# Differential attention with transposed scores: four heads at once in row or column groups of the array

## The chip, the cores and the metric

The kernel runs on one core of a Trainium2 chip. The metric is the device time of one execution in microseconds. The engines of the core are PE (matrix multiplication, with PEld for its weight loads), DVE (vector), ACT (scalar functions), POOL and SP (which here issues DMAs). PE writes to PSUM, eight banks of 512 f32 per partition; the other engines work between SBUF and PSUM, POOL in SBUF alone.

## The reference

A two-layer network on `x` of shape 2 x 256 x 512. Six stages add to `x` one after the other: cross attention over 4096 keys, a state-space mixer, a ternary feed-forward layer, an attention over the memory, differential attention, and a feed-forward layer with 4-bit weights. The fifth is the one that changes:

```
q, k: 32 heads of 16 (two per head pair), v: 16 heads of 32, T = S = 256
q = q * 16 ** -0.5
attn = nan_to_num(einsum('bhtd,bhsd->bhts', q, k))
attn = softmax(attn + causal)                       # causal: -inf above the diagonal
lam = exp(sum(lq1 * lk1)) - exp(sum(lq2 * lk2)) + LAMBDA_INIT
attn = attn.reshape(B, 16, 2, T, S)
attn = attn[:, :, 0] - lam * attn[:, :, 1]
out = einsum('bhts,bhsd->bhtd', attn, v)
out = out * rsqrt(mean(out * out, -1) + 1e-05) * g * (1 - LAMBDA_INIT)
return out.reshape(B, T, 512) @ Wo.T
```

## The kernel before

Each stage is a block with one instruction list per engine, written out by hand; the lists are tied together by semaphores (`wait_ge`, `then_inc`), and a barrier of all engines ends each block. So the order on an engine is the order in which the code emits, and stages don't overlap, apart from DMA loads that SP issues ahead.

The stage of interest is `diff_attention_stage`. `diff_project` normalises `x`, turns it, and makes Q and K with channels on the partitions (a pair of heads is 32 partitions, four pairs are a chunk of 128) and V with tokens on the partitions. K is kept twice, `KTS[0]` with the odd halves of each pair set to zero and `KTS[1]` with the even ones, so that a matmul over the 32 rows of a pair gives one head's scores. `diff_scores` runs over 48 units. A unit is one query tile of 128 and either two pairs with 128 keys (first query tile) or one pair with 256 keys (second), so always 512 score columns in one PSUM bank. PE makes the scores (L2093), DVE applies the causal bound (L2164) and takes the row maximum (L2170), ACT takes the exponential per head with the maximum as bias and the row sum accumulated (L2136), DVE inverts the sums and combines the two heads of the pair (L2176 to L2195), PE turns the result (L2103), ACT places it in SBUF (L2144), and PE multiplies with V (L2113). PE emits for each step the scores of the next unit, the turn of the unit before and the product of the one before that. `diff_out` takes the root mean square per head, scales, turns the result by 128x128 blocks (L2276), multiplies with `wo` (L2285) and adds to `x` (L2263). While the stage runs, SP loads the packed weights of the next stage (`packed.load`).

Other lines that the prediction uses: L1988, the projections; L656, L670, L695, L708 and L718, matmuls of the cross attention, of which L708 and L718 use four column groups (`tile_position=(0, 32 * j)`); L505, a maximum over four PSUM banks there; L537, a reciprocal; L1525, a product over 2048 columns in the ternary layer; L1783, a cast of 2048 columns on ACT.

Of the kernel before, what the change touches and what calls it, by code (L numbers as in the profile page):

```python
# [1916 lines left out]
FMAX = float(np.finfo(np.float32).max)  # L1917


def diff_attention_stage(k, a, packed):  # L1920

    nc = k.nc
    names = ("wq", "wk", "wv", "wo")
    loaded = k.sem("diff_loaded")
    with ExitStack() as ctx:
        w = {n: k.sb(ctx, "d_" + n, [P, DC, D]) for n in names}
        w |= {n: k.sb(ctx, n, [P, DHW]) for n in ("lq1", "lk1", "lq2", "lk2")}
        w["subln"] = k.sb(ctx, "subln", [P, DV])
        QT_ = k.sb(ctx, "dQ", [P, DC, TOKENS])
        KTS = [k.sb(ctx, f"dK{i}", [P, DC, TOKENS]) for i in range(2)]  # L1930
        V = k.sb(ctx, "dV", [P, TILES, D])
        O = k.sb(ctx, "dO", [P, TILES, D])
        neg_lam = k.sb(ctx, "neg_lam", [P, 1])
        diff_project(k, a, w, loaded, QT_, KTS, V, neg_lam)
        diff_scores(k, QT_, KTS, V, O, neg_lam, packed)
        diff_out(k, w, O)


def diff_project(k, a, w, loaded, Q, KTS, V, neg_lam):
# [5 lines left out]
    parity_set = k.sem("parity_set")  # L1945
    lam_chain = k.sem("lam_chain")
    lam_exp = k.sem("lam_exp")
    with ExitStack() as ctx:
        parity = k.sb(ctx, "parity", [P, 2])
        ramp = k.sb(ctx, "ramp", [P, 2], mybir.dt.int32)  # L1950
        junk = k.sb(ctx, "lam_junk", [P, DHW])
        dots = k.sb(ctx, "dots", [P, 2])
        exps = k.sb(ctx, "lam_exps", [P, 2])

# [14 lines left out]
        @block.gpsimd  # L1969
        def _(pool):  # L1970
            nc.gpsimd.iota(ramp[:, :], [[0, 2]], base=0, channel_multiplier=1).then_inc(parity_set, 1)  # L1971
# [20 lines left out]
        def _(act):  # L1992
            act.wait_ge(lam_chain, 2)
            nc.scalar.activation(exps[:, :], dots[:, :], ACT.Exp).then_inc(lam_exp, 1)
            act.wait_ge(parity_set, 3)
            for m in range(DC):
                act.wait_ge(proj_taken[0], DC + m + 1)
                nc.scalar.activation(KTS[1][:, m, :], ps[:, DC + m, :], ACT.Copy, scale=parity[:, 1:2]).then_inc(proj_taken[1], 1)
# [5 lines left out]
        def _(dve):  # L2004
            dve.wait_ge(parity_set, 1)

            nc.vector.tensor_scalar(ramp[:, :], ramp[:, :], DHW, None, ALU.bitwise_and).then_inc(parity_set, 1)
            dve.wait_ge(parity_set, 2)
            nc.vector.tensor_scalar(parity[:, 0:1], ramp[:, 0:1], -1.0 / DHW, 1.0, ALU.mult, ALU.add)
            nc.vector.tensor_scalar(parity[:, 1:2], ramp[:, 1:2], 1.0 / DHW, None, ALU.mult).then_inc(parity_set, 1)  # L2010
            dve.wait_ge(parity_set, 3)
            step = Chain(dve, lam_chain)
            dve.wait_ge(loaded, 16 * len(w))
            for i in range(2):
                step(nc.vector.tensor_tensor_reduce(junk[:, :], w[f"lq{i + 1}"][:, :], w[f"lk{i + 1}"][:, :], 1.0, 0.0,
                                                    ALU.mult, ALU.add, dots[:, i:i + 1]))
            dve.wait_ge(lam_exp, 1)

            step(nc.vector.tensor_scalar(neg_lam[:, :], exps[:, 1:2], exps[:, 0:1], -LAMBDA_INIT,
                                         ALU.subtract, ALU.add))  # L2020
            for m in range(DC):
                dve.wait_ge(proj_ready, m + 1)
                nc.vector.tensor_scalar(Q[:, m, :], ps[:, m, :], float(DHW) ** -0.5, None, ALU.mult).then_inc(proj_taken[0], 1)
            for m in range(DC):
                dve.wait_ge(proj_ready, DC + m + 1)
                nc.vector.tensor_scalar(KTS[0][:, m, :], ps[:, DC + m, :], parity[:, 0:1], None, ALU.mult).then_inc(proj_taken[0], 1)


def diff_scores(k, Q, KTS, V, O, neg_lam, packed):
# [5 lines left out]
    per = P // DV  # L2035
    units = [(b, q, heads) for b in range(BATCH) for h in range(DH) if h // per % 2 == 0
             for q, heads in ((0, (h, h + per)), (1, (h,)), (1, (h + per,)))]
    caps_zero = k.sem("caps_zero")
    caps_set = k.sem("caps_set")
    scored = k.sem("d_scored")  # L2040
    capped = k.sem("d_capped")
    peaked = k.sem("d_peaked")
    exped = k.sem("d_exped")
    inv_chain = k.sem("d_inv_chain")
    combined = k.sem("d_combined")
    turned = k.sem("d_turned")
    placed = k.sem("d_placed")
    summed = k.sem("d_summed")
    copied = k.sem("d_copied")

    def pairs(q):

        return (2, P) if q == 0 else (1, SEQ)

    with ExitStack() as ctx:
        CAP = k.sb(ctx, "CAP", [P, QT, BANK])
        SC = k.sb(ctx, "dSC", [P, 2, BANK])
        NM = k.sb(ctx, "dNM", [P, len(units), 4])
        SM = k.sb(ctx, "dSM", [P, len(units), 4])
        A = k.sb(ctx, "dA", [P, 2, SEQ])  # L2060
        B = k.sb(ctx, "dB", [P, 2, SEQ])
        AT = k.sb(ctx, "dAT", [P, 2, SEQ])
        block = ctx.enter_context(nc.Block())

# [5 lines left out]
        @block.gpsimd  # L2070
        def _(pool):
            nc.gpsimd.memset(CAP[:, :, :], FMAX).then_inc(caps_zero, 1)
            pool.wait_ge(caps_zero, 1)
            for q in range(QT):
                n, keys = pairs(q)
                view = CAP[:, q, :].rearrange("p (n s) -> p n s", s=keys)

                nc.gpsimd.affine_select(out=view, in_=view, compare_op=ALU.is_ge, fill=-FMAX, base=q * P,
                                        pattern=[[0, 2 * n], [-1, keys]], channel_multiplier=1).then_inc(caps_set, 1)

        @block.tensor
        def _(pe):
            def scores(u):
                b, q, heads = units[u]
                keys = pairs(q)[1]
                if u >= 2:
                    pe.wait_ge(capped, u - 1)
                t = b * QT + q
                for p, h in enumerate(heads):
                    rows = slice(h % per * DV, (h % per + 1) * DV)  # L2090
                    for i in range(2):
                        col = (2 * p + i) * keys
                        mm = nc.tensor.matmul(ps[:, u % 2, col:col + keys], Q[rows, h // per, t * P:(t + 1) * P],  # L2093
                                              KTS[i][rows, h // per, b * SEQ:b * SEQ + keys],
                                              start=True, stop=True, tile_position=(rows.start, 0))
                mm.then_inc(scored, 1)

            def turn(u):
                pe.wait_ge(combined, u + 1)
                if u >= 2:  # L2100
                    pe.wait_ge(placed, u - 1)
                for i in range(2):
                    mm = nc.tensor.transpose(ps[:, 2 + u % 2, i * P:(i + 1) * P], A[:, u % 2, i * P:(i + 1) * P],  # L2103
                                             k.ident[:, :])
                mm.then_inc(turned, 1)

            def weigh(u):
                b, q, heads = units[u]
                pe.wait_ge(placed, u + 1)
                for i in range(2):  # L2110

                    pair, kt = (heads[i], 0) if q == 0 else (heads[0], i)
                    mm = nc.tensor.matmul(ps[:, 4 + b * QT + q, pair * DV:(pair + 1) * DV], AT[:, u % 2, i * P:(i + 1) * P],  # L2113
                                          V[:, b * QT + kt, pair * DV:(pair + 1) * DV],
                                          start=kt == 0, stop=kt == q)
                mm.then_inc(summed, 1)


            scores(0)
# [445 lines left out]
```

## Time and profile before

| | |
|---|---|
| median of three runs | 1503.4 us (1501.36 to 1507.11) |
| profiled execution | 1505.76 us, of which the span of the program 1503.8 |
| mean granted TensorE clock | 0.864 of 2.4 GHz |
| busy: PE, DVE, ACT, POOL | 84%, 62%, 42%, 28% of the span |

The profile is of one execution. Times are microseconds, unless marked ns. A busy share is the part of the span in which the engine's own instructions ran. [...]

### The profile page before, as it was taken

The numbers are of one execution on the slowest core, as the hardware profiler recorded it, in microseconds if no ns is written. First come the engines' busy times: TensorE is split into PE (matmuls) and PEld (weight loads), VectorE is DVE, ScalarE is ACT, GpSimd is POOL, SyncE is SP. The second block draws the span as 40 slices with busy tenths as digits, with TensorE's granted clock in tenths as the row PEclk, the third lists the DMA queues.
The fourth block names the chain that finished last, engine by engine and source line by source line (L and its number), as shares of the span: only waits on it lengthen the run. The fifth ranks groups of instructions, "written<-read, shape, count | busy, mean of one in ns | idle before, by whom it ended". The sixth has DMA issues, their size and how long they took to land. (4 is left out here: it accounts for less than half of the span.)

```text
span 1503.8 us, 23720 instructions
## 1 busy us (share of the span) xinstructions
PE 1264.2 (84%) x7538; PEld 744.8 (50%) x7538; DVE 934.9 (62%) x1583; ACT 628.0 (42%) x979; POOL 421.2 (28%) x216
## 2 busy tenths in 40 slices
PE   1799989999899984988865664999988899968998
PEld 0245544455454542445432233888863577754443
DVE  3977767677677724847654664667661477776552
ACT  1066656666565653533220524346531345530001
POOL 3367867678586670035000001000000000000000
PEclk9999999999999996985677887999988755557999
DMA  9644545445442116222000003554431500000000
GB/s 225 183 151 144 176 132 176 133 146 176 124 149 56 43 29 253 84 71 97 29 0 28 1 1 142 195 195 166 168 116 54 231 1 1 1 1 0 0 1 28
DMA packets 78016, 146.74 MB, mean 98 GB/s; under 512 B 10736, under 2 KB 48624, under 8 KB 72304
## 3 DMA queue, kind: packets, MB, share of 16 engines
q1 hardware_dynamic: 75568, 144.33, 29.4%
q10 hardware_dynamic: 2368, 1.31, 0.5%
q8 instruction: 54, 0.88, 0.3%
q14 instruction: 26, 0.21, 0.0%
HBM read 115.72 MB, written 1.05 MB: 78 GB/s over the span
## 5 line engine op out<-in xcount | busy, mean ns | idle before, releaser
L515 DVE TENSOR_REDUCE MX<-ps 128x512 f32 x448 | 293.5, 689 | 115.2 <-PE ps L670 93.7
L438 POOL TENSOR_TENSOR PS<-PR 128x1024 f32<-128x1024 f32 x128 | 302.2, 2376 | 136.0 <-ACT PR L577 114.0
L577 ACT ACTIVATE PR<-ps 128x1024 f32<-128x1024 f32 x256 | 251.9, 1023 | 145.1 <-PE ps L695 121.7
L670 PE MATMUL ps<-KST,QST 96*128 96x512 bf16 (+1 forms) x448 | 162.1, 392 | 26.3 <-issue 9.2
L695 PE MATMUL ps<-QST,KST 128*128 (+1 forms) x1024 | 161.9, 277 | 3.2 <-ACT PR L577 2.6
L708 PE MATMUL ps<-PR,V 128*32 128x256 f32 x2048 | 137.6, 386 | 0.0
L695 PEld LDWEIGHTS ps<-QST,KST 128*128 (+1 forms) x1024 | 99.4, 99 | 51.4 <-issue 10.3
L2093 PE MATMUL ps<-dK,dQ 32*128 32x128 f32 (+1 forms) x256 | 96.3, 539 | 2.0 <-DVE dSC L2164 1.1
L1783 ACT CAST HIGH<-RAW 128x2048 fp32r<-128x2048 f32 x31 | 59.3, 1911 | 84.2 <-PE ps L1729 48.8
L670 PEld LDWEIGHTS ps<-KST,QST 96*128 (+1 forms) x448 | 44.1, 98 | 89.9 <-issue 54.4
L708 PEld LDWEIGHTS ps<-PR,V 128*32 128x32 f32 x2048 | 54.5, 109 | 64.5 <-issue 36.0
L1848 DVE TENSOR_TENSOR LOW<-RAW,HIGH 128x2048 fp32r<-128x2048 f32 x31 | 71.1, 2292 | 24.0 <-ACT HIGH L1783 24.0
L718 PE MATMUL ps<-PS,ones 128*32 128x256 f32 x1024 | 81.2, 384 | 1.1 <-POOL PS L438 0.9
L2457 PE MATMUL ps<-UT,GUW 128*128 128x512 f32 x176 | 78.7, 602 | 1.9 <-PEq L104 1.9
L2093 PEld LDWEIGHTS ps<-dK,dQ 32*128 32x128 f32 x256 | 63.7, 313 | 12.1 <-issue 2.1
L2136 ACT ACTIVATE dSC<-dSC,dNM 128x128 f32<-128x128 f32 (+1 forms) x128 | 56.9, 445 | 25.8 <-DVE dNM L2170 25.8
L2164 DVE SCALAR_TENSOR_TENSOR dSC<-ps,CAP 128x512 f32<-128x512 f32 x48 | 33.2, 692 | 50.8 <-PE ps L2093 34.5
L1690 POOL CAST HIGH<-RAW 128x2048 fp32r<-128x2048 f32 x1 | 1.9, 1890 | 217.6 <-DMA RAW<-in_mem_t 217.6
L1971 POOL IOTA ramp<- 128x2 int32 x1 | 0.1, 135 | 207.5 <-POOLq L104 207.5
L2457 PEld LDWEIGHTS ps<-UT,GUW 128*128 128x128 f32 x176 | 34.0, 194 | 44.7 <-issue 44.7
L1729 PE MATMUL ps<-HIGH,UH 128*128 128x512 f32 x128 | 50.7, 396 | 3.9 <-DVEq L1842 2.2
L2394 POOL IOTA lane<- 128x1 int32 x1 | 0.1, 133 | 190.5 <-SPq L104 190.5
(315 smaller groups left out, 2234.3 us busy)
## 6 DMA issues: line engine op xcount, KB each, us to landing
KF<-in_ctx_t SPq DMA_DIRECT2D x32, 512.0 KB, 3.7
V<-in_ctx_v SPq DMA_DIRECT2D x64, 256.0 KB, 2.9
RAW<-in_mem_t SPq DMA_DIRECT2D x16, 1024.0 KB, 4.8
RAW<-in_mem SPq DMA_DIRECT2D x16, 1024.0 KB, 4.8
KST<-KHI SPq DMA_DIRECT2D x252, 64.0 KB, 2.0
ABS<-in_ternary SPq DMA_DIRECT2D x24, 512.0 KB, 4.4
KST<-KMID SPq DMA_DIRECT2D x128, 64.0 KB, 2.2
XN<-in_ternary SPq DMA_DIRECT2D x12, 512.0 KB, 3.3
```

The costliest lines, as they stand in the source:

```text
L438: nc.gpsimd.tensor_tensor(PS[:, i, :], PR[:, 2 * (i % 2), :], PR[:, 2 * (i % 2) + 1, :], ALU.add)\
L515: nc.vector.reduce_max(MX[:, j, q, bass.ds(2 * it + blk, 1)], ps[:, ROW_BANK[n], :], AX_X).then_inc(row_maxed, 1)
L577: nc.scalar.activation(PR[:, i % 4, :].rearrange("p (a n) -> p a n", a=2), ps[:, 2 * (i % 2):2 * (i % 2) + 2, :], ACT.Exp).then_inc(probs_ ...
L670: mm = nc.tensor.matmul(ps[:, bank, :], QST[0:SPLIT, bass.ds(g, 1), j, q * P:(q + 1) * P].rearrange("p g t -> p (g t)"), kst[0:SPLIT, j, b ...
L695: mm = nc.tensor.matmul(out, kst[:, j, bass.ds((it * 8 + i) * P, P)], QST[:, bass.ds(g, 1), j, :].rearrange("p g t -> p (g t)"), start=Tru ...
L708: mm = nc.tensor.matmul(ps[XD * j:XD * (j + 1), SUMS, 0:SEQ], V[:, i // 4, i % 4, XD * j:XD * (j + 1)], PR[:, i % 4, j * SEQ:(j + 1) * SEQ ...
L718: mm = nc.tensor.matmul(ps[XD * j:XD * (j + 1), SUMS, SEQ:2 * SEQ], ones[:, :], PS[:, i, j * SEQ:(j + 1) * SEQ], start=False, stop=False, ...
L1783: nc.scalar.copy(HIGH[:, slot, :, :], RAW[:, slot, :, :]).then_inc(high_done, 1)
L1848: nc.vector.tensor_tensor(LOW[:, slot, :, :], RAW[:, slot, :, :], HIGH[:, slot, :, :].bitcast(F32), ALU.subtract).then_inc(low_done, 1)
L2093: mm = nc.tensor.matmul(ps[:, u % 2, col:col + keys], Q[rows, h // per, t * P:(t + 1) * P], KTS[i][rows, h // per, b * SEQ:b * SEQ + keys] ...
L2136: last = nc.scalar.activation(SC[:, u % 2, cols], SC[:, u % 2, cols], ACT.Exp, bias=NM[:, u, i:i + 1], accum_out=SM[:, u, i:i + 1])
L2457: mm = nc.tensor.matmul(ps[:, 2 * (m % 2) + half, :], W[:, m, col:col + P], k.UT[:, g, :], start=g == 0, stop=g == DC - 1)
```

## The change

The scores are made a second time in the other direction, and the stage is laid out anew over 12 units; a unit is now a query tile and either two chunks with 128 keys or one chunk with 256 keys, for all four pairs of a chunk, each pair in a bank of its own.

- `row_scores` puts a causal table `below` (0 or -3e38, bf16) into four banks with an identity as weights and adds the scores of the four pairs, one pair in each of the four row groups of the array (`tile_position=(j * DV, 0)`). DVE takes the negated row maxima over the four banks at once (`peak`). The scores themselves are not used further. `split_peaks` bounds the maxima and splits them into two fp32r parts, PE turns those (`turn_peaks`), and ACT places them in `MT` (`place_peaks`).
- `scores` makes keys x queries: K as weights, Q moving, four row groups into banks 0 to 3. The maxima are added by one more matmul per pair, with a selection table `pick` as weights and `MT` moving. ACT takes one exponential over the four banks (`exps`), DVE bounds it by 1 and multiplies by a 0/1 table (`keep`).
- `use` multiplies with V as weights (32 columns) and the exponentials moving, the four pairs in four column groups (`tile_position=(0, j * DV)`); the sums come from further matmuls with a table that has a single column of ones. The results have channels on the partitions, so nothing is turned.
- The sums are inverted, multiplied by 1 or by minus lambda (`share`), spread over the partitions by a matmul with a table, and multiplied on (`mix`). The squares are summed per pair and their inverse root is spread again by matmuls (`gather_squares`, `spread_norm`). `project` multiplies with `wo` in the same block; `diff_out` and its block are gone.
- The tables are made by POOL in the block of `diff_project`. The two copies of K are one tensor `KP`; buffers of `wq`, `wk`, `wv`, `k.U` and `k.UT` are used again.

Its core (the lines taken away are those of `diff_scores` and `diff_out` as printed above):

```diff
...
+    units = [(b, q, chunks) for b in range(BATCH) for c in range(0, DC, 2)
+             for q, chunks in ((0, (c, c + 1)), (1, (c,)), (1, (c + 1,)))]
...
+            def row_scores(u):
+                b, q, chunks = units[u]
+                keys = (P, SEQ)[q]
+                t = b * QT + q
+                if u >= 2:
+                    pe.wait_ge(peaked, u - 1)
+                for j in range(heads):
+                    nc.tensor.matmul(ps[:, 4 * (u % 2) + j, :], k.identb[:, :], tables.below[:, q, :],
+                                     start=True, stop=False, skip_group_check=True)
+                for n, c in enumerate(chunks):
+                    for j in range(heads):
+                        mm = nc.tensor.matmul(ps[:, 4 * (u % 2) + j, 2 * n * keys:2 * (n + 1) * keys],
+                                              Q[place(j), c, t * P:(t + 1) * P], KP[place(j), c, :, b * SEQ:b * SEQ + keys],
+                                              start=False, stop=True, tile_position=(j * DV, 0), skip_group_check=True)
+                mm.then_inc(row_scored, 1)
...
+            def turn_peaks(b):
+                pe.wait_ge(peaked, N - 1 + b)
+                pe.wait_ge(peak_split, b + 1)
...
             def scores(u):
...
+                pe.wait_ge(peak_placed, b + 1)
+                if u:
+                    pe.wait_ge(exped, u)
+                col = 0
+                for c in chunks:
                     for i in range(2):
+                        for kt in range(q + 1):
+                            for j in range(heads):
+                                key = (b * QT + kt) * P
+                                nc.tensor.matmul(ps[:, j, col:col + P], KP[place(j), c, i, key:key + P],
+                                                 Q[place(j), c, t * P:(t + 1) * P], start=col == 0, stop=False,
+                                                 tile_position=(j * DV, 0), skip_group_check=True)
+                            col += P
+                for n, c in enumerate(chunks):
+                    for j in range(heads):
+                        peaks = MT[place(j), b, :, q * P:(q + 1) * P]
+                        out = ps[:, j, :]
+                        if q:
+                            peaks = peaks.unsqueeze(2).broadcast_to([DV, 2, QT, P])
+                            out = out.rearrange("p (i t s) -> p i t s", t=QT, s=P)
+                        else:
+                            out = out[:, n * SEQ:(n + 1) * SEQ].rearrange("p (i s) -> p i s", s=P)
+                        mm = nc.tensor.matmul(out, tables.pick[place(j), c, :], peaks, start=False, stop=True,
+                                              tile_position=(j * DV, 0), skip_group_check=True)
...
+            def use(u):
+                b, q, chunks = units[u]
+                if q == 0 and b * DC + chunks[0] >= 2:
+                    pe.wait_ge(taken, b * DC + chunks[0])
+                pe.wait_ge(kept, u + 1)
+                P4 = PT[u % 2]
+                for n, c in enumerate(chunks):
+                    for kt in range(q + 1):
+                        for j in range(heads):
+                            h = c * heads + j
+                            if q:
+                                moving = P4[:, j, :].rearrange("p (i t s) -> p i t s", t=QT, s=P)[:, :, kt, :]
+                            else:
+                                moving = P4[:, j, n * SEQ:(n + 1) * SEQ].rearrange("p (i s) -> p i s", s=P)
+                            out = ps[place(j), 4 + c % 2, :].rearrange("p (i s) -> p i s", s=SEQ)
+                            nc.tensor.matmul(out[:, :, q * P:(q + 1) * P], V[:, b * QT + kt, h * DV:(h + 1) * DV], moving,
+                                             start=q == 0, stop=False, tile_position=(0, j * DV), skip_group_check=True)
+                for n, c in enumerate(chunks):
+                    for i in range(2):
+                        row = DV - 1 - (2 * c + i)
+                        for kt in range(q + 1):
+                            col = (i * QT + kt) * P if q else (2 * n + i) * P
+                            for j in range(heads):
+                                mm = nc.tensor.matmul(ps[place(j), SUMS_AT[b], q * P:(q + 1) * P],
+                                                      tables.one_column[:, row:row + DV], P4[:, j, col:col + P],
+                                                      start=q == 0 and c == 0 and i == 0, stop=False,
+                                                      tile_position=(0, j * DV), skip_group_check=True)
+                mm.then_inc(used, 1)
...
+            def spread_inverse(b, c):
+                n = b * DC + c
+                pe.wait_ge(inverse_ready, b + 1)
+                if b == 0 and c:
+                    pe.wait_ge(weighted, n)
...
+            for u in range(N):
+                row_scores(u)
+            turn_peaks(0)
             scores(0)
+            turn_peaks(1)
+            for u in range(N):
+                if u + 1 < N:
                     scores(u + 1)
+                use(u)
+                if 0 <= u - N // 2 - 1 < DC:
+                    spread_inverse(0, u - N // 2 - 1)
+            for c in range(DC):
+                spread_inverse(1, c)
+            gather_squares(0)
+            spread_norm(0)
+            gather_squares(1)
+            pe.wait_ge(weighted, BATCH * DC)
+            project(0)
+            spread_norm(1)
+            for t in range(1, TILES):
+                project(t)
...
+            for b in range(BATCH):
+                for u in range(b * N // 2, (b + 1) * N // 2):
                     peak(u)
+                split_peaks(b)
+            for u in range(N):
+                keep(u)
+                if u == N // 2:
+                    invert_sums(0)
+                if u >= N - DC:
+                    mix(0, u - (N - DC))
+            invert_sums(1)
+            invert_norm(0)
+            for c in range(DC):
+                mix(1, c)
+            norm(0)
+            invert_norm(1)
+            norm(1)
...
```

The last two parts are the order on PE and on DVE. On ACT the order is `place_peaks(0)`, the exponentials of the 12 units with `place_peaks(1)` after the first, the copies `take` of finished results and three `square` among them, then `take(1, 3)`, `square(0, 3)`, `root(0)`, four `square` of the second half of the tokens and `root(1)`.

## Rows read from the trace of the kernel before

**Rows 1.** The page: busy time, and tenths in 40 slices of the span.
```profile
span 1503.8 us, 23720 instructions
...
PE 1264.2 (84%) x7538; PEld 744.8 (50%) x7538; DVE 934.9 (62%) x1583; ACT 628.0 (42%) x979; POOL 421.2 (28%) x216
...
PE   1799989999899984988865664999988899968998
...
PEclk9999999999999996985677887999988755557999
```

**Rows 2.** Timeline, ends of the stage: start, us, engine line, [idle before].
```profile
1179.87 1.99 PE L2093 MATMUL ps<-dK,dQ 32*128 32x128 f32 x12 [0.93 <-PEq L1948]
...
1342.22 2.48 DVE L2211 COPY dO<-ps 128x512 f32<-128x512 f32 x4 [2.33 <-PE ps L2113]
...
1371.43 0.69 DVE L2263 TENSOR_TENSOR X<-X,ps 128x512 f32<-128x512 f32 x1 [2.74 <-PE ps L2285]
```

**Rows 3.** Timeline of PE alone in the middle of `diff_scores`.
```profile
1243.05 0.69 PE L2103 MATMUL ps<-ident,dA 128*128 128x128 f32 x2
1243.53 0.90 PE L2113 MATMUL ps<-dV,dAT 128*128 128x32 f32 x4
1244.36 2.07 PE L2093 MATMUL ps<-dK,dQ 32*128 32x256 f32 x4
1246.36 0.69 PE L2103 MATMUL ps<-ident,dA 128*128 128x128 f32 x2
...
1247.67 2.07 PE L2093 MATMUL ps<-dK,dQ 32*128 32x128 f32 x8
```

**Rows 4.** Table of stretches: length, busy by engine (count), PEclk, DMA share, GB/s.
```profile
823.00:840.00 17.00, 12.20 (x57) 4.91 (x55) 5.34 (x8) 11.13 (x14) 0.00 (x0) 0.99 0.00 0
741.00:754.00 13.00, 9.86 (x44) 3.03 (x40) 11.54 (x17) 0.00 (x0) 0.00 (x0) 1.00 0.00 1
...
1184.50:1340.00 155.50, 151.22 (x519) 119.26 (x519) 116.34 (x317) 77.95 (x300) 0.00 (x0) 0.50 0.11 47
669.00:741.00 72.00, 61.56 (x168) 37.74 (x168) 50.43 (x160) 22.54 (x28) 29.78 (x22) 0.50 0.20 66
1020.00:1060.00 40.00, 40.00 (x203) 33.65 (x202) 28.05 (x26) 23.86 (x40) 0.00 (x0) 1.00 0.44 157
```

**Rows 5.** Timeline of the last third of the projections, at full clock.
```profile
1165.05 13.90 PE L1988 MATMUL ps<-d_wv,UT 128*128 128x512 f32 x32
```

**Rows 6.** Timeline of PE alone in the cross attention, with four column groups.
```profile
302.08 0.60 PE L670 MATMUL ps<-KST,QST 96*128 x2
302.60 1.07 PE L708 MATMUL ps<-PR,V 128*32 128x256 f32 x16
303.49 0.61 PE L718 MATMUL ps<-PS,ones 128*32 128x256 f32 x8
304.04 0.39 PE L670 MATMUL ps<-KST,QST 96*128 x1
```

**Rows 7.** Groups by form, POOL: count | busy us, mean ns | idle before.
```profile
L2078 POOL TENSOR_SCALAR_AFFINE_SELECT CAP<-CAP 128x512 f32<-128x512 f32 x2 | 1.2, 626 | 0.1
L2072 POOL MEMSET CAP<- 128x1024 f32 x1 | 1.0, 957 | 49.2 <-POOLq L1948 49.2
```

**Rows 8.** Groups by form, DVE, and the last two of ACT.
```profile
L505 DVE TENSOR_REDUCE MX<-ps 128x4 f32<-128x2048 f32 x16 | 35.4, 2282 | 22.1 <-PE ps L656 21.8 <-PE ps L660 0.3
...
L1525 DVE SCALAR_TENSOR_TENSOR H<-H,h_rinv,lnw 128x2048 f32<-128x2048 f32 x4 | 9.4, 2352 | 0.1
...
L2184 DVE TENSOR_SCALAR dSM<-dSM,neg_lam 128x1 f32<-128x1 f32 x32 | 6.5, 204 | 0.1
...
L537 DVE RECIPROCAL OT<-OT 128x256 f32<-128x256 f32 x1 | 1.8, 1753 | 27.9 <-ACT OT L611 27.9
...
L539 DVE TENSOR_TENSOR OT<-OT 128x256 f32<-128x256 f32 x1 | 0.4, 426 | 0.0
...
L1783 ACT CAST HIGH<-RAW 128x2048 fp32r<-128x2048 f32 x31 | 59.3, 1911 | 84.2 <-PE ps L1729 48.8 <-PE ps L1750 35.4
L2144 ACT COPY dAT<-ps 128x256 f32<-128x256 f32 x48 | 17.9, 372 | 56.5 <-PE ps L2103 56.5
```

More of the change, by code:

```diff
@@ L2068, in _ @@
             packed.load(sp)
[L2070 to L2079, printed above, removed]
@@ L2146, in _, with take @@
-            for u in range(len(units) + 1):
-                if u < len(units):
-                    exps(u)
-                if u >= 1:
-                    place(u - 1)
+                act.wait_ge(scored, u + 1)
+                if u >= 2:
+                    act.wait_ge(used, u - 1)
+                nc.scalar.activation(PT[u % 2][:, :, :], ps[:, 0:heads, :], ACT.Exp).then_inc(exped, 1)
+            def take(b, c):
+                act.wait_ge(used, whole_at[b, c] + 1)
+                nc.scalar.copy(OS[b][:, c, :], ps[:, 4 + c % 2, :]).then_inc(taken, 1)
@@ new lines, in _ @@
+            place_peaks(0)
+            for u in range(N):
+                exps(u)
+                if u == 0:
+                    place_peaks(1)
+                for (b, c), at in whole_at.items():
+                    if at == u - 1:
+                        take(b, c)
+                if u >= N - 3:
+                    square(0, u - (N - 3))
+            take(1, DC - 1)
+            square(0, DC - 1)
+            root(0)
+            for c in range(DC):
+                square(1, c)
+            root(1)
@@ new lines, in split_peaks @@
+            def split_peaks(b):
+                dve.wait_ge(peaked, N // 2 * (b + 1))
+                bound(nc.vector.tensor_scalar(MX[:, b, :, :, :], MX[:, b, :, :, :], -FMAX, FMAX, ALU.max, ALU.min))
+                for i in range(2):
+                    slots = tables.slots[:, b, :, i, :].rearrange("p q (j s) -> p q j s", s=DV)
+                    high = slots[:, :, :, 0:DC]
+                    bound(nc.vector.tensor_copy(high.bitcast(F32R), MX[:, b, :, :, i::2]))
+                    last = nc.vector.tensor_tensor(slots[:, :, :, DC:2 * DC].bitcast(F32R), MX[:, b, :, :, i::2], high,
+                                                   ALU.subtract)
+                last.then_inc(peak_split, 1)
@@ new lines, in invert_norm, with norm @@
+            def invert_norm(b):
+                dve.wait_ge(rooted, b + 1)
+                nc.vector.reciprocal(ROOT[:, b, :], ROOT[:, b, :]).then_inc(norm_ready, 1)
+            def norm(b):
+                dve.wait_ge(mixed, DC * (b + 1))
+                dve.wait_ge(norm_spread, b + 1)
+                for half in range(2):
+                    chunks = slice(2 * half, 2 * half + 2)
+                    nc.vector.scalar_tensor_tensor(OT[:, chunks, rows_of(b)], U[:, chunks, rows_of(b)], w["subln"][:, :],
+                                                   ps[:, NORM_AT[b][half], :].rearrange("p (c s) -> p c s", s=SEQ),
+                                                   ALU.mult, ALU.mult).then_inc(normed, 1)
@@ L2537, in lay_out @@
         a["lq" + i], a["lk" + i] = row(g["L1_attn_lambda_q" + i]), row(g["L1_attn_lambda_k" + i])
-    a["subln"] = row(g["L1_attn_subln_weight"])
+    a["subln"] = np.tile(g["L1_attn_subln_weight"], P // DV).reshape(P, 1)
     def packed(w):
```

400 lines of the change are left out of this document (205 added, 195 removed).

## The prediction, made before the changed kernel ran

> **What bounds the kernel now.** I read the page's busy shares and slices first [rows 1]: PE is busy for 84% of a 1503.8 us span, and the granted clock falls to 5 tenths in four slices where the changed code runs. The stages follow each other behind barriers, so what this stage loses or gains moves everything after it. The timeline gives the stage's ends [rows 2]: its first score starts at 1179.87 and its last addition ends at 1371.43 + 0.69 = 1372.12, so **192.3 us** are at stake. The scores, up to the copies at 1342.22, take 162 of them, `diff_out` the rest.
>
> Inside, one unit is one head pair (48 units), and the timeline of PE shows a unit every 3.31 us, 1243.05 to 1246.36 [rows 3]: transposes 0.69, value products 0.90, scores 2.07, end on end. The reader is to see that PE is the bound, and why: an f32 matmul makes two passes, so four matmuls of 128 columns are eight records; a record uses 32 of the array's 128 rows, one after the other, and takes 2.07 less some 0.35 of drain by eight, 0.213 us, for 128 columns. [...] By the table of stretches [rows 4] the clock is 0.50 from 1184.5 to 1340 with PE 97% busy. Another such stretch is 669 to 741 (0.50 at 85% busy), while 741 to 754 and 823 to 840 have 1.00 and 0.99 at 76% and 72%. So busy time alone doesn't bring the clock; in both slow stretches many matmuls use only 16 or 32 rows.
>
> **Prices.** At 2.4 GHz one f32 pass of 512 columns is 13.90 / 32 = 0.43 us [rows 5], so 256 columns 0.215 and 128 columns 0.107. The cross attention already puts four f32 matmuls of 128x32 weights side by side in the four column groups: 16 records of 256 columns end after 1.07 us, 8 after 0.61 [rows 6]. Eight more cost 0.46, two rounds of about 0.215, so four run in the time of one. A bf16 pass of 512 columns costs 0.60 less 0.39, 0.21 us [rows 6]; an fp32r pass about the same (203 records in 40 us with some short ones among them [rows 4]). No row shows four *row* groups side by side. Bounds: as in the column groups (4 for 1), or one after the other, as in [rows 3]. I take the first, as the nearest row with four tiles of one array; the second is a rival.
>
> **What goes.** All of the 192.3 us: cap, row maximum, four to eight small steps and two transposes per unit, the copies of O, the squares by head, 16 transposes and one barrier. POOL's `CAP` setup (1.0 + 1.2 us [rows 7]) goes too. The new tables take POOL seven memsets and ten selects of 256 to 1024 columns, by those rows some 12 us from 1130.5; the projections on PE run until 1179, so they are hidden by over 30 us, and cost those 12 if that cover were gone. Two 512-column DVE steps for `pick` (0.7 each) and four of 0.2 stand before the first evacuation of Q; DVE idles there for the weights. SP's queue is the same but for the shape of `subln`; nothing.
>
> **What comes, 1: row scores and maxima.** 12 units, each with four heads' banks. PE at full clock: four bf16 masks 0.86, two rounds of four f32 passes of 512 columns 0.86, two changes between tile shapes, 0.1 each: 1.9 us. DVE reduces 128x2048 from PSUM in 2.28 [rows 8], and two sets of four banks alternate, so DVE paces: first unit 2.1, eleven reductions 25.1, `split_peaks(0)` five small steps of about 0.2 [rows 8], then transposes 0.6, their placing 0.6 on ACT (256 columns take 0.37, L2144 [rows 8]) and handoffs 0.2, all ahead of `scores(0)`. **30 us.** PE's queue holds `scores(0)` behind `turn_peaks(0)`, and everything else behind that.
>
> **2: the main loop.** Per unit, at full clock: S, scores = 8 rounds x 0.107 + the maxima by `pick`, one round 0.215, + 0.3 to get in and drain = 1.4. E, one exponential of 128x2048 = 1.91 (the cast of that size [rows 8]) + 0.05. K, `keep`, 2.35 + 0.05 (L1525 [rows 8]). U, `use` = 16 passes of 256 columns in four rounds 0.86 + 32 of 128 in eight rounds 0.86 + 0.2 = 1.9. Scores of the next unit wait for the exponentials (banks 0 to 3 are single), `use(u)` stands behind `scores(u+1)` on PE, and `scores(u+2)` behind `use(u)`. So two units pass per S + E + K + U = 7.65: a period of **3.8**, against S + E = 3.35 and S + U = 3.3. That is the lower bound. Upper bound: 128-column rounds need a record every 27 ns, and the closest spacing that [rows 6] keep up is a round of 0.215 by four, 54 ns. At that, S and U each grow by 0.87, PE alone is then the bound, and the period 4.8. In the trace the tile's moving columns forced that pace, so nothing shows a limit there; I take the middle, **4.3**. Loop: 11 x 4.3 + 8.5 for the last = 55.8; `invert_sums(0)` on DVE (0.43, 1.75 and 0.43: L537 and L539 [rows 8]) delays `keep(7)` by about 1, and four `spread_inverse` on PE cost 0.85 each, half of it in the chain: + 3. **59 us**, bounds 52.7 and 66.6.
>
> **3: the tail,** from the last `use`, at 0.0. Sums inverted 2.7; eight spreading matmuls, 16 passes of 0.215, to 6.3; `gather_squares(0)` to 8.2; root 8.75; reciprocal 1.75, which stands ahead of `mix(1, ...)` on DVE, to 10.5; four mixes of 0.69 [rows 2] + 0.43 [rows 8] + waits = 1.22 to 15.4; square, gather to 16.6; root to 17.1, reciprocal to 18.9. Meanwhile `norm(0)` ends at 16.95, PE projects tile 0 to 20.5, spreads the second norm to 22.2, projects tiles 1 to 3 (3.44 each) to 32.6; last addition 33.4. PE is idle for over half of the first 17 us, so some of it runs at 1.2 GHz: PE parts on the path double, up to + 8.6. **37 us**, bounds 33.4 and 42.
>
> **Sum.** 30 + 59 + 37 = 126 in place of 192.3: 66 less. The profiled execution took 1505.8 (span and 2.0 around it), so 1439.6; it lies 2.4 above the median of the three runs, so **1437**. With all lower bounds 116 us, 1427; with all upper bounds of this case 139, 1450.
>
> [...] Between the column-group products and L670, whose 96 rows take the whole array, the trace has the next matmul at 304.04, before the 303.49 + 0.61 = 304.10 at which the former drain ends [rows 6]. [...]
>
> **The rivals.** *Issue-bound PE.* If short records can't follow each other faster than 1.07 / 16 = 67 ns [rows 6], with the drain counted in, 84 to 88 records per unit are 5.8 us: period 6.0, 19 us more on the loop, 1456. For: the loop issues four times the records of [rows 3] in the time. Against: that pace is set by the 256 columns. Chance 0.06. [...]
>
> *The clock stays low.* For: the stage has 0.50 now, and DVE and ACT leave PE gaps of a quarter. Against: four groups fill the array, and other stretches hold 1.00 at 72 to 76% busy [rows 4]. All at 1.2 GHz: row phase 12 x 3.7 + 2 = 46, loop 11 x 5.95 + 10.9 + 7.6 = 84, tail 42: 172, so 1483. In part: 1450 to 1483. Chance 0.12, three quarters of it below 1470.
>
> *Row groups don't overlap (the other side).* Then the four heads go one after the other, as all score matmuls do in [rows 3]. At full clock a row-score unit is 4.6 and S is 4.6: 57 + 87 + 37 = 181, 1492. But matmuls on 32 rows, one at a time, go with 0.50 in [rows 4]: unit 8.9, period 12.9, 109 + 167 + 42 = 318, 126 more than now: 1629. It ends slower as soon as over about a tenth of the stage is at the low clock, since only 11 of those 137 us are to spare. The change would then not do what its words say. Chance 0.09: 0.07 at the low clock, 0.02 at a clock high enough to come out about as before.
>
> **Numbers.** Forecast 1427 to 1450, chance 0.71; issue-bound 0.06; low clock 0.12; serial groups 0.09; 0.02 for a cause that I don't see and that leaves the time as it was. The range 1424 to 1470 holds 0.71 + 0.06 + 0.09 = 0.86, less a margin for the tail, whose waits I chained. Half a per cent, 7.5 us, is about what a measurement here can tell from no change. Faster by more: 0.71 + 0.06 + 0.12 = 0.89; slower 0.07; within 0.04.
>
> **What the new profile would show.** Four score records starting within a few tens of ns, then a step of 0.107 (right) or each 0.107 after the last (serial). Reductions of 2.28 end on end for 27 us. A loop of 3.8 to 4.8 per unit with PE waiting for `keep`. Granted clock near 1 from 1180 to 1260. A tail of 33 to 42 with two reciprocals of 1.75 on its path. I am wrong if the loop's period is over 6, if the clock stays at 0.5, or if the tail is over 50.

## The result

| | median | runs |
|---|---|---|
| before | 1505.26 us | 4 (1501.36 to 1507.9) |
| after | **1428.76 us** | 4 (1427.99 to 1429.63) |

The ratio is 0.950, with a 95% interval of 0.9473 to 0.9527: 76 us less. The forecast was 1437 with a range of 1424 to 1470.

The profile after begins, as before [rows 1], with the busy shares, the tenths of PE and the granted clock in 40 slices:

```profile
span 1426.6 us, 24464 instructions
...
PE 1187.7 (83%) x8247; PEld 673.1 (47%) x8250; DVE 879.4 (62%) x1312; ACT 580.9 (41%) x706; POOL 432.0 (30%) x231
...
PE   1889989898899997598885575499999698887998
...
PEclk9999999999999998799557887799999799999999
```

PE's busy share has hardly moved (84% to 83%). What went is the run of 5 to 7 tenths in the clock's slices after the middle of the span, where the changed stage stands.

The timeline of the stage: its first mask, the first transposed scores, and the last addition to `X`, against the ends in [rows 2].

```profile
1182.18 0.81 PE L2178 MATMUL ps<-below,identb 128*128 128x512 bf16 x3 [1.46 <-PEq L2010]
...
1211.30 1.17 PE L2209 MATMUL ps<-dQ,dK 32*128 32x128 f32 x32 [0.68 <-ACT dMT L2317]
...
1295.64 0.69 DVE L2437 TENSOR_TENSOR X<-X,ps 128x512 f32<-128x512 f32 x1 [2.75 <-PE ps L2287]
```

1295.64 + 0.69 - 1182.18 = 114.1 us, where 192.3 stood. That is 78.1 less, and the spans differ by 77.2, so the stage accounts for the whole. The three parts of it are 29.1 (to 1211.30), 52.6 (the loop, to the first step on its last sums at 1263.86) and 32.5.

The table of stretches for these three parts (length, busy time by engine with counts, granted clock, DMA share, GB/s), which answers to [rows 4]:

```profile
1182.00:1211.00 29.00, 25.22 (x177) 9.46 (x180) 26.60 (x17) 0.34 (x1) 0.00 (x0) 1.00 0.74 300
1211.00:1264.00 53.00, 44.26 (x1044) 33.13 (x1044) 36.15 (x30) 28.43 (x25) 0.00 (x0) 1.00 0.01 2
1264.00:1296.00 32.00, 26.55 (x80) 16.10 (x80) 14.99 (x21) 4.66 (x9) 0.00 (x0) 0.95 0.00 0
```

The granted clock is 1.00 where it was 0.50. The profile gives it as a share of full speed, and no run shows that speed itself: the prediction's 2.4 and 1.2 GHz stand for 1.00 and 0.50. In the first part DVE is busy for 26.6 of 29 us, in the second no engine is busy all the time (PE 84%, DVE 68%), so there a chain sets the pace.

The row phase, DVE's own timeline: six reductions, five small steps between, six more.

```profile
1184.13 13.54 DVE L2367 TENSOR_REDUCE dMX<-ps 128x16 f32<-128x2048 f32 x6 [16.36 <-PE ps L2182]
...
1198.58 13.54 DVE L2367 TENSOR_REDUCE dMX<-ps 128x16 f32<-128x2048 f32 x6
```

13.54 / 6 = 2.26 each, end on end. Now two units of the loop, timeline of all engines without the weight loads:

```profile
1222.24 2.29 DVE L2386 SCALAR_TENSOR_TENSOR d_wq<-d_wq,keep 128x2048 f32<-128x2048 f32 x1 [1.82 <-ACT d_wq L2323]
...
1222.35 1.17 PE L2209 MATMUL ps<-dQ,dK 32*128 32x128 f32 x32
...
1223.26 0.50 PE L2222 MATMUL ps<-dMT,pick 32*128 32x256 f32 x8
1223.81 1.88 ACT L2323 ACTIVATE dPT<-ps 128x2048 f32<-128x2048 f32 x1 [0.73 <-PE ps L2222]
...
1224.59 1.07 PE L2241 MATMUL ps<-d_wq,dV 128*32 128x256 f32 x16 [0.83 <-DVE d_wq L2386]
...
1225.47 1.06 PE L2249 MATMUL ps<-d_wq,one_column 128*32 128x128 f32 x32
1225.72 2.29 DVE L2386 SCALAR_TENSOR_TENSOR dPT<-dPT,keep 128x2048 f32<-128x2048 f32 x1 [1.18 <-ACT dPT L2323]
1226.46 1.17 PE L2209 MATMUL ps<-dQ,dK 32*128 32x128 f32 x32
...
1229.83 2.29 DVE L2386 SCALAR_TENSOR_TENSOR d_wq<-d_wq,keep 128x2048 f32<-128x2048 f32 x1 [1.82 <-ACT d_wq L2323]
```

The reader is to see the chain: scores 1222.35, exponential 1223.81 to 1225.69, `keep` from 1225.72. In every other unit PE waits 0.83 for `keep` before its value products (L2241), in the unit between some 0.3, and the next scores (L2209, 1226.46) stand behind those. Two units pass from 1222.24 to 1229.83: 7.59, a period of **3.79**. And 32 score records, two for each of 16 matmuls, end 1.17 after the first begins. The first four end after 0.39 and each four more add 0.11, so less a drain of about 0.28 it is 27 to 28 ns a record. That is a mean. The records overlap: the maxima start at 1223.26, 0.26 before the last score record ends. PE's timeline of these scores, of what has started by 1222.36 and of what has started by 1222.38:

```profile
1222.35 0.37 PE L2209 MATMUL ps<-dQ,dK 32*128 32x128 f32 x1
1222.35 0.39 PE L2209 MATMUL ps<-dQ,dK 32*128 32x128 f32 x4
```

So four records, one of each row group, start within about 0.02 us of each other, as the prediction said they would if the groups run side by side.

The tail, in order of time: sums inverted, inverse spread, squares gathered, first root inverted, norm applied, the four projections.

```profile
1263.86 0.42 DVE L2391 TENSOR_SCALAR dR<-ps 128x256 f32<-128x256 f32 x1 [1.01 <-PE ps L2249]
...
1266.52 3.72 PE L2261 MATMUL ps<-dR,spread 128*128 128x256 f32 x16 [2.72 <-DVE dR L2393]
...
1270.08 1.89 PE L2272 MATMUL ps<-slots,gather 128*128 128x256 f32 x8
...
1272.51 1.75 DVE L2407 RECIPROCAL d_root<-d_root 128x256 f32<-128x256 f32 x1 [6.04 <-ACT d_root L2337]
...
1278.36 1.40 DVE L2414 SCALAR_TENSOR_TENSOR UT<-U,subln,ps 128x512 f32<-128x512 f32 x2
...
1279.90 3.67 PE L2287 MATMUL ps<-d_wo,UT 128*128 128x512 f32 x8 [0.18 <-DVE UT L2414]
...
1285.14 10.46 PE L2287 MATMUL ps<-d_wo,UT 128*128 128x512 f32 x24
```

DVE stands idle for 6.04 ahead of L2407, since on PE the sum of the squares of the first half of the tokens (L2272) waits behind the spreading of the second half's inverse (L2261), and the root on ACT needs that sum.

### The profile page after: what moved, and what is told of

The parts are those of the page before. It is cut to its first block and busy times, and to the rows that moved or that the text cites. A ratio compares the mean times of both kernels' runs of the same rounds, so it can differ in the third digit from the quotient of the medians.

```text
span 1426.6 us, 24464 instructions
## 1 busy us (share of the span) xinstructions
PE 1187.7 (83%) x8247; PEld 673.1 (47%) x8250; DVE 879.4 (62%) x1312; ACT 580.9 (41%) x706; POOL 432.0 (30%) x231
## 5 line engine op out<-in xcount | busy, mean ns | idle before, releaser
L2608 PE MATMUL ps<-UT,GUW 128*128 128x512 f32 x176 | 77.2, 592 | 1.9 <-PEq L104 1.9
L2608 PEld LDWEIGHTS ps<-UT,GUW 128*128 128x128 f32 x176 | 33.4, 190 | 43.9 <-issue 43.9
L430 POOL TENSOR_TENSOR KMID<-KF,KHI 128x1024 bf16<-128x1024 f32 x25 | 53.2, 2128 | 0.0
L1750 PE MATMUL ps<-HIGH,PH 128*128 128x512 f32 x128 | 51.1, 400 | 0.2 <-DVE PL L1879 0.2
L1729 PE MATMUL ps<-HIGH,UL 128*128 128x512 f32 x128 | 50.9, 398 | 0.0
L1729 PE MATMUL ps<-LOW,UH 128*128 128x512 f32 x128 | 50.9, 397 | 0.0
L1750 PE MATMUL ps<-HIGH,PL 128*128 128x512 f32 x128 | 49.9, 390 | 0.0
```

The source lines that it names most:

```text
L1729: mm = nc.tensor.matmul(ps[:, slot * QT + q, :], u[:, c, t * P:(t + 1) * P], keys[:, slot, c, :], start=c == 0 and i == 0, stop=c == DC - ...
L1750: mm = nc.tensor.matmul(ps[:, 4 + b * QT + q, :], probs[:, slot, q, i * P:(i + 1) * P], values[:, slot, i, :], start=False, stop=False, sk ...
L2608: mm = nc.tensor.matmul(ps[:, 2 * (m % 2) + half, :], W[:, m, col:col + P], k.UT[:, g, :], start=g == 0, stop=g == DC - 1)
```

## The experiments

All were timed in several rounds beside the kernel before. Theory 1, the prediction's: four groups side by side give four matmuls for one, the loop is paced by half of S + E + K + U (scores, exponential, `keep`, `use`), the tail by one chain through DVE. The rivals were that the gain is the clock's alone, that PE's rate of issue sets the loop, and that PE's own queue sets the tail.

### Order in the row groups

```diff
-                for c in chunks: for i in range(2): for kt in range(q + 1): for j in range(heads):
+                for j in range(heads): for c in chunks: for i in range(2): for kt in range(q + 1):
                     nc.tensor.matmul(ps[:, j, col:col + P], KP[place(j), c, i, key:key + P], ...)
```

The same matmuls of `scores`, but all those of one pair ahead of those of the next.

> The changed kernel with one edit: in `scores` the pair (row group) is the outermost loop, so that four matmuls of one row group follow each other before the next group. Same instructions, same results. Theory 1 (the gain is four row groups side by side, and PE starts matmuls in program order): the eight rounds of 0.109 become some 29 steps of 0.109, S grows from 1.4 by 2.3 us, the loop is paced by S + E = 5.6 us instead of 3.8, 12 units cost 20 to 25 us, so about 1451 us, clock still near 1. Theory 2 (PE sorts waiting matmuls into free row groups by itself): no change, 1429. Theory 3 (narrow matmuls one at a time also bring the clock back to half): S 6.5, 1490 or more, granted clock near 0.5 in the loop.

Measured: 1450.69 us (1448.48 to 1458.84), ratio 0.963 [0.9586, 0.9675]. First PE's timeline of one unit at full clock, then two stretches of the loop:

```profile
1247.60 2.48 PE L2209 MATMUL ps<-dQ,dK 32*128 32x128 f32 x29
1249.82 0.39 PE L2222 MATMUL ps<-dMT,pick 32*128 32x256 f32 x3
1249.92 0.38 PE L2209 MATMUL ps<-dQ,dK 32*128 32x128 f32 x2
...
1250.58 1.07 PE L2241 MATMUL ps<-dPT,dV 128*32 128x256 f32 x16
```

```profile
1215.00:1236.00 21.00, 20.83 (x248) 16.62 (x246) 5.03 (x4) 6.33 (x5) 0.00 (x0) 0.63 0.01 2
1236.00:1285.00 49.00, 46.86 (x744) 37.76 (x744) 27.19 (x21) 19.50 (x18) 0.00 (x0) 0.97 0.01 2
```

S is 1250.58 - 1247.60 = 2.98 in place of 1.41 (1222.35 to 1223.76, the end of the maxima), about halfway to the 4.6 that the prediction worked out for one group after another. So the order of emission counted, though not alone: at 2.98 some of the next pair's records must have joined in. The maxima by `pick` (L2222, 1249.82) even start ahead of score records that stand before them in the program (1249.92). With U at 2.1, PE is now end on end, 5.1 per unit. The clock also fell, to 0.63 for 21 us in which PE was 99% busy with fewer groups abreast. But the second row has the same order at 0.97 for the next 49 us, at 96% busy, and the profile of the second set of runs of the changed kernel (below), with the groups innermost, has a short fall near the same place, at the second unit of the loop:

```profile
1212.00:1216.00 4.00, 3.17 (x51) 1.88 (x48) 2.82 (x2) 1.88 (x1) 0.00 (x0) 0.67 0.01 4
```

So it is not shown that the order lowered the clock. The number 1451 was met by luck. The expected 5.6 for the period (S + E, with S at 3.7) was too long, 5.1 was measured. The loop took 77.3 us in the profile in place of 52.6: 12 x 1.3 = 16 for the longer period, and most of the other 9 in the stretch at the lower clock, for which theory 1 had nothing.

### Order in the column groups

```diff
-                for n, c in enumerate(chunks): for kt in range(q + 1): for j in range(heads):
+                for j in range(heads): for n, c in enumerate(chunks): for kt in range(q + 1):
```

In both loops of `use`, the products with V and the sums.

> The changed kernel with one edit: in `use` the pair (column group) is the outermost loop, for the value products and for the sums. Same instructions, same results. Theory 1 (program order decides): `use` grows from 1.9 to some 6 us, PE alone paces the loop at 7.2 us instead of 3.8, so about 1429 + 40 = 1469 us. Theory 2 (PE sorts waiting matmuls into free column groups by itself): no change, 1429. With theory 3 (clock falls with one group at a time) 1510 or more.

Measured: 1435.64 us (1433.54 to 1440.31), ratio 0.9529 [0.9495, 0.9563]. PE's timeline of one unit:

```profile
1225.94 1.17 PE L2209 MATMUL ps<-dQ,dK 32*128 32x128 f32 x32
1226.86 0.49 PE L2222 MATMUL ps<-dMT,pick 32*128 32x512 f32 x4
1227.28 1.09 PE L2241 MATMUL ps<-dPT,dV 128*32 128x256 f32 x16
1228.17 2.44 PE L2249 MATMUL ps<-dPT,one_column 128*32 128x128 f32 x32
1230.54 1.17 PE L2209 MATMUL ps<-dQ,dK 32*128 32x128 f32 x32
```

1469 missed. The value products, four records of one pair in a row, take 1.09 as before; the sums, eight in a row, 2.44 in place of 1.06. With the starts of L2222 and L2209 above (1249.82 ahead of 1249.92) this reads as if matmuls of a free group start ahead of those queued for a busy one, far enough for four in a row (1.09) and not for eight (2.44); how far was not measured. PE is end on end at 1230.54 - 1225.94 = 4.60 a unit, 0.8 more than 3.79, some 9 us over the loop. The whole time rose by 7, but the intervals of the two ratios overlap, so this reading rests on the timeline.

### Full-height work in the kernel before

```diff
                 t = b * QT + q
+                for i in range(4):                  # 8 in the second
+                    nc.tensor.matmul(ps[:, u % 2, i % 4 * P:(i % 4 + 1) * P], k.identb[:, :], k.identb[:, :],
+                                     start=True, stop=True)
                 for p, h in enumerate(heads):
```

Four (then eight) bf16 products over all 128 rows ahead of the scores of each unit of `diff_scores`, their results overwritten.

> The kernel before with work added: ahead of each unit's scores PE makes four bf16 products of 128 columns of the identity with itself, on all 128 rows, into the bank that the scores then overwrite; nothing else changes. Theory A (the clock of 0.5 in that stage comes from matmuls that use 32 rows one at a time, and full-height work brings it back): granted clock rises towards 1, PE needs under 2.5 us per unit instead of 3.31, DVE and ACT then pace it at about 2.9, and the kernel is some 20 us FASTER than before, 1485, although it does more. Theory B (clock not decided by that): clock stays 0.5, PE needs 0.43 more per unit, 48 units, + 20 us: 1525.

> As the run with four, with eight added products per unit. Theory A: clock near 1, PE some 2.7 us per unit, 1485 to 1490. Theory B: clock 0.5, 0.85 more per unit, + 41 us: 1546. If four do not lift the clock and eight do, the amount of full-height work counts.

Measured: 1525.05 (1522.93 to 1525.5), ratio 1.0115 [1.0086, 1.0144], and 1545.77 (1542.14 to 1548.16), ratio 1.0244 [1.0209, 1.0279]. The stretch of `diff_scores` with eight:

```profile
1184.00:1340.00 156.00, 153.37 (x725) 122.29 (x723) 93.16 (x251) 62.14 (x240) 1.06 (x2) 0.52 0.13 54
```

The clock stayed at 0.52 (0.50 with four), and the work cost its time, so the gain couldn't be had in the old layout in this way. An estimate speaks against a gain of the clock's alone all the same. The table of stretches of the kernel before, for the whole stage:

```profile
1179.87:1372.12 192.25, 175.30 (x592) 132.54 (x592) 136.53 (x344) 80.82 (x306) 2.13 (x3) 0.55 0.11 46
```

DVE's own instructions fill 136.5 of the 192.3 us, and one DVE step was read at both clocks: in the kernel with the other order in the row groups, `keep` took 2.29 at a granted clock of 0.50 (at 1213.06) and 2.29 again at full clock (at 1235.90). If the others hold their time as `keep` does, the old layout at full clock would still need 136.5 us, and at least 22 of the 78 us belong to the new layout. How the other 56 divide between the clock and the four-for-one of the groups stays open, since no run had the one without the other; so does what brought the clock back.

### Smaller pieces

```diff
-                                nc.tensor.matmul(ps[:, j, col:col + P], KP[...], Q[place(j), c, t * P:(t + 1) * P], ...)
+                            for half in range(2): for j in range(heads):
+                                nc.tensor.matmul(ps[:, j, col:col + P // 2], KP[...], Q[place(j), c, at:at + P // 2], ...)
```

> The transposed scores of each unit are made in pieces of 64 moving columns in place of 128: twice the records and weight loads for the same columns, nothing else changed and nothing left out. Theory 1 (moving columns set the pace of four groups side by side, 0.107 for a round of 128): a round of 64 takes 0.053, S stays 1.4, the period 3.79, the time 1428. Theory 2 (a record, or its load of weights, needs some 27 ns of PE whatever its columns, which the rounds of 128 just reach): eight rounds of 0.107 more, S grows by 0.86, the period by half of it to 4.2, and the time by about 5 us, to 1433.

Measured: 1438.65 us (1435.57 to 1440.66), ratio 0.9567 [0.9547, 0.9588]. The timeline, scores on PE and their weight loads, the products that follow them, the next scores:

```profile
1227.88 1.91 PEld L2211 LDWEIGHTS ps<-dQ,dK 32*128 32x128 f32 x64 [0.44 <-issue]
1227.91 2.01 PE L2211 MATMUL ps<-dQ,dK 32*128 32x64 f32 x64 [0.20 <-ACT d_wq L2325]
...
1230.15 1.07 PE L2243 MATMUL ps<-d_wq,dV 128*32 128x256 f32 x16
...
1232.28 0.45 PE L2211 MATMUL ps<-dQ,dK 32*128 32x64 f32 x8 [0.19 <-ACT dPT L2325]
```

64 records take 2.01, less a drain of 0.27 again 27 ns each, with half the columns. So theory 2, and by columns the 128 of the changed kernel come to the same 27 ns (13.90 / 32 for 512 [rows 5], a quarter of that, and four groups). S is 2.24, PE end on end, the period 4.37. That is 0.58 more, 6 to 7 us in the loop. The loop as a whole took 62.3 us in place of 52.6, which is nearly all of the 9.9 by which the time rose. Most of the rest lies in its first two units, 5.4 and 6.3 from one exponential to the next, where the clock was low for a part:

```profile
1213.00:1225.00 12.00, 10.52 (x212) 8.34 (x209) 5.20 (x6) 4.23 (x3) 0.00 (x0) 0.72 0.01 1
```

In the last three units PE, which has no gaps left, also has the spreading products to do, and the step is 5.2. Whether the matmuls or their weight loads (also 64, in 1.91) set the 27 ns wasn't told apart.

### Shorter maxima

```diff
-    ps[...].rearrange("p j (n s) -> p j n s", s=keys),
+    ps[...].rearrange("p j (n s) -> p j n s", s=keys)[:, :, :, 0:keys // 2],
```

> The maxima are taken over the first half of the keys alone, so that a reduction reads 128x1024 in place of 128x2048 (left out: the other half of the keys in the maxima). Theory 1 (DVE paces the row phase, PE is close behind with 1.9 to 2.1 per unit): the reductions wait for PE, the units follow each other by PE's time, and the row phase gets shorter by 2 to 4 us, no more: 1424 to 1426. Theory 2 (PE was held only by DVE's release of the banks and would take far less): each reduction takes 1.15, the phase 13 us less: 1415.

The kernel leaves out the second half of the keys in the maxima. Measured: 1426.4 us (1422.95 to 1432.74), ratio 0.9496 [0.9471, 0.9521], so the whole time can't be told from that of the changed kernel. The profile can tell. DVE's timeline of the row phase:

```profile
1181.61 1.23 DVE L2367 TENSOR_REDUCE dMX<-ps 128x8 f32<-128x1024 f32 x1 [0.82 <-PE ps L2182]
1183.65 1.23 DVE L2367 TENSOR_REDUCE dMX<-ps 128x8 f32<-128x1024 f32 x1 [0.81 <-PE ps L2182]
```

The reduction is halved, but the units follow each other by 2.04, PE's time (1.9 in the prediction), and DVE waits 0.8 in each. The phase took 25.6 (29.1), 3.5 less, in theory 1's bounds. Making the maxima cheaper alone is worth that at most, since PE comes next.

### The tail's order, the loop in halves, and both

The changed kernel was run again beside these three.

```diff
-            for c in range(DC):
-                spread_inverse(1, c)
             gather_squares(0)
+            for c in range(DC):
+                spread_inverse(1, c)
...
-            take(1, DC - 1)
             square(0, DC - 1)
+            take(1, DC - 1)
```

```diff
-                nc.scalar.activation(PT[u % 2][:, :, :], ps[:, 0:heads, :], ACT.Exp).then_inc(exped, 1)
+                for half in range(2):
+                    cols = slice(half * SEQ, (half + 1) * SEQ)
+                    nc.scalar.activation(PT[u % 2][:, :, cols], ps[:, 0:heads, cols], ACT.Exp).then_inc(exped, 1)
```

In the second, `keep` is halved in the same way, the columns of a unit are laid out key tile first, and `use` waits for the half that it reads.

> The changed kernel once more, beside the three kernels that follow, so that differences of a few us between them can be read on one chip. Expected: 1429, a ratio of 0.95 to the kernel before.

> In the tail only the order is changed: PE sums the squares of the first half of the tokens ahead of the four spreading products of the second half, and ACT takes the last square of that half ahead of the last copy. Theory 1 (the chain through the root, the reciprocal of 1.75 and the mixes behind it sets the tail, as the prediction chained it): DVE's idle time of 6.04 ahead of the first reciprocal root goes to about 1, the tail falls from 32.5 to about 27, and the time by 5 to 6 us, to about 1423. Theory 2 (PE's own queue sets the tail, the spreading and projecting products end on end): the time stays within 1 us.

> In the main loop the exponentials and the step keep are made in two halves of 256 columns per bank, one behind the other, so that keep runs beside the second exponential and the products of the first half can start earlier. Nothing is left out. Theory 1 (the period is half of S + E + K + U, because use waits for keep and the scores after next stand behind use): the first half of K is hidden, use no longer waits, and S + E with one more step sets the period, 3.4 to 3.5 in place of 3.79: 3 to 4 us less, about 1425. Theory 2 (PE's rate of issue sets the period): no change in time, or some longer for the added steps.

> The new order of the tail and the halves of the loop together. If the two gains are of different stretches they add: 8 to 10 us less than the changed kernel, about 1420, and a ratio of 0.944 to the kernel before. If both hang on the same thing, no more than the larger of the two.

| | median of 5 | ratio to before |
|---|---|---|
| changed kernel | 1427.97 (1425.93 to 1432.43) | 0.949 [0.9464, 0.9516] |
| tail | 1422.29 (1415.94 to 1423.49) | 0.9432 [0.9405, 0.9458] |
| halves | 1423.61 (1421.9 to 1424.71) | 0.945 [0.943, 0.9471] |
| both | **1418.02** (1414.72 to 1420.31) | **0.9413** [0.9389, 0.9436] |

DVE's timeline in the tail's kernel, sums and first reciprocal root:

```profile
1263.63 0.42 DVE L2391 TENSOR_SCALAR dR<-ps 128x256 f32<-128x256 f32 x1 [1.01 <-PE ps L2249]
...
1266.14 1.75 DVE L2407 RECIPROCAL d_root<-d_root 128x256 f32<-128x256 f32 x1
...
1289.26 0.69 DVE L2437 TENSOR_TENSOR X<-X,ps 128x512 f32<-128x512 f32 x1 [2.74 <-PE ps L2287]
```

L2407 no longer waits, and the tail is 1289.95 - 1263.63 = 26.3 (32.5): the chain through DVE did set it. `keep` in the kernel with halves, each row two halves of one unit, and PE's value products and next scores between:

```profile
1225.63 2.36 DVE L2391 SCALAR_TENSOR_TENSOR d_wq<-d_wq,keep 128x1024 f32<-128x1024 f32 x2 [1.17 <-ACT d_wq L2326]
...
1228.00 1.07 PE L2242 MATMUL ps<-d_wq,dV 128*32 128x256 f32 x16
...
1229.17 2.36 DVE L2391 SCALAR_TENSOR_TENSOR dPT<-dPT,keep 128x1024 f32<-128x1024 f32 x2 [1.18 <-ACT dPT L2326]
...
1230.20 1.12 PE L2210 MATMUL ps<-dQ,dK 32*128 32x128 f32 x29 [0.25 <-ACT dPT L2326]
```

The period is 3.54, against the 3.4 to 3.5 expected. The value products no longer wait for `keep`, and the next scores wait 0.25 for the exponentials, so S + E sets the period now and K was on the chain before. The two gains, 5.7 and 4.4 us, add to the 10.0 of both, as they lie in different stretches. The kernel with the tail's new order and the kernel with both are faster than the changed one: the intervals of their ratios don't touch its interval. That of the halves alone overlaps it, so its gain rests on the profile, where the loop took 48.5 us (52.6 and 54.2 in the two profiles of the changed kernel).

## Why the prediction was right

The mechanisms held; two of the three terms were too large. The sum was 126 us for the stage, and 114.1 were measured, under its lower bounds (116). That the forecast is only 8 us too high, with a sum that is 12 too high, is in part luck: it took off 2.4 because the profiled execution before lay above the median, and neither the fourth run before (median 1505.26, profiled 1505.76) nor the runs after (1428.76, profiled 1428.32) bear that out.

- **Row scores and maxima**: 30, measured 29.1. DVE paces with 2.26 per unit (2.28), and PE is close behind with 2.04, as the shorter maxima showed.
- **The main loop, the mis-sized term**: 59, measured 52.6. The step that failed is the middle value of 4.3 for the period. It stood between 3.8 (a record every 27 ns) and 4.8 (every 54 ns, the closest spacing seen in [rows 6]); by the working's own terms, S + U with 0.87 more in each, that upper bound should have been 5.0. Records of 128 columns come every 27 ns, so the period was 3.79, the lower bound and its formula. The spacing of 54 ns seen for four groups with 256 columns was that of their columns (0.215 by four), and the working said so; the middle was caution without a row behind it. `keep` in halves confirmed the formula: with half of K hidden, `use` no longer waits, and the period falls to S + E.
- **The tail**: 37, measured 32.5. At full clock its chain gave 33.4, and it can be followed row by row from the end of the last `use`: root's start at 8.2 (measured 1272.00 - 1263.8 = 8.2), end of its reciprocal 10.5 (10.5), end of the first norm 16.95 (1278.36 + 1.40 - 1263.8 = 16.0), last addition 33.4 (32.5). The surcharge for a clock of 0.50 was the error. The kernel before has such a fall (PE without work from 751.4, clock 0.50 from 754.5), but here the clock was 0.95 (0.75 from 1272 to 1278), and the one slow group of products, spreading the first norm (L2280, 3.17 us for 8 records in place of 1.89), ran beside DVE's mixes, which ended later. The tail's order, which the prediction chained without asking whether it could be otherwise, cost 6 us.
- **What goes and what is hidden**: the additional tables on DVE and POOL cost nothing. The block that makes them takes 58.6 us from its first DVE instruction to its last copy of V (1120.93 to 1179.57 before, 1122.67 to 1181.33 after). At a change of tile shape the next record starts 0.07 ahead of the former's modelled end (1227.28 against 1226.86 + 0.49, in the kernel with the other column order), and 0.06 ahead in [rows 6]. The sum had 0.1 for each change, the author's estimate, which no run shows.
- **The rivals.** Issue-bound PE: not at 128 columns, where four records come per 0.109, but close, as 64 columns showed. Serial row groups: not in this order of emission; in the other order S more than doubles (2.98 in place of 1.41). Low clock: not in the first two parts here (1.00). It did come for short stretches in other profiles of the loop, with the groups innermost too (0.67 for 4 us), and once for some 20 us, and no run shows why.

## What to carry to other kernels

Matmuls on a quarter of the array went four for one here when those of the four groups alternated in the program (four records of 128 columns per 0.11 us, a quarter of the 0.43 that one of 512 takes [rows 5]), and S rose from 1.41 to 2.98 us when they didn't, so write the loop over groups innermost; a piece of 64 columns (f32, with weights of its own) cost as much here as one of 128, 27 ns. Where the loop is a chain over engines with one buffer, work out its period as the chain divided by the units that share it (7.59 by two here, 3.79), and halve the steps of the chain to take out what they wait for (3.54). Before settling on an order for a tail, ask at each idle stretch which queued work stands ahead of what is waited for: a swap of two lines was worth 6 us.

## What the runs showed of the hardware

- An f32 record with weights of its own took 27 ns of PE on the mean whether its moving side had 64 columns (64 records in 2.01 us) or 128 (32 in 1.17), with four groups side by side at a granted clock of 1.00. Whether the matmul or its weight load sets that isn't known.
- The order of starts on PE was not always that in which the code emits: maxima started at 1249.82 ahead of scores at 1249.92 that the program puts first. Four records in a row of one group cost nothing (1.09 for 16 value products, 1.07 with the groups innermost), eight in a row more than doubled the time of the sums (2.44 in place of 1.06).
- With the same matmuls in another order the granted clock was 0.63 over 21 us, with PE 99% busy, and 0.97 over the next 49 us, with PE 96% busy. So in these stretches a busy PE was no sign of a high clock, and the order alone doesn't explain the fall.
